# Attention: the row sums of a head's first 8 key tiles on GpSimd instead of TensorE, and the final products two steps later

## The chip, the cores and the metric

One Trainium2 chip; the kernel runs on 8 of its cores at once, each with half of the rows of one of four batch items. The time is that of the slowest core, in microseconds on the device. The median of 3 runs of the kernel before is 752.48 us (750.17 to 807.78).

## The reference, cut to what matters

A layer of cross attention (16 heads of 64, 1024 queries and 1601 keys per batch item) with a residual, then a feed-forward block whose inputs and weights are rounded blockwise to FP4 values. The change is in the softmax of the attention:

```python
a = jnp.einsum('bmhd,bnhd->bhmn', qw, kw) / jnp.sqrt(jnp.float32(QSIZE))
a = jnp.where(key_mask[:, None, None, :], a, -jnp.inf)
a = jax.nn.softmax(a, axis=-1)
o = jnp.einsum('bhmn,bnhd->bmhd', a, vw).reshape(B, M, HEADS * KSIZE)
return o @ Wo + bo
```

The kernel computes exp(score - max) unnormalised, multiplies it by the values, sums it over the keys, and divides at the end. To keep float32 precision with TensorE's faster float32r format, each exponent is held as a rounded part (`p_hi`) and a remainder (`p_lo`).

## The kernel before, in words

Each core runs four stages: the projections of keys, values and queries (`project`), the attention (`attend`, from about 212 to 572 us), the output projection, and the feed-forward block. In `attend` a core has 512 query rows. The keys of a head are 13 tiles of 128; a *step* is one tile, numbered e = 13 h + t over all 16 heads. Scores are held with keys on partitions and the 512 queries along the row.

The order on every engine is written out by hand, in loops over the steps, and engines meet by counting semaphores. TensorE in step e:

1. The first item of `beside[e]`, if there is one.
2. `scores(e + 2)`: two matmuls (L709, L710) into one of three score banks.
3. `weigh_high(e)`: values by the rounded exponents (L720).
4. The other items of `beside[e]`.
5. `weigh_low` of tile e - 2 (of the last two tiles of a head one step behind them, by `low_at`): L728 sums the rounded exponents over the keys, by a stationary matrix `sum_only` with ones in its last two columns, and L729 weighs the remainders, with the ones that stand beside the values summing them. Both add up in `l_bank`, 66 rows.

The items beside the steps come from `plan`. The maximum of the scores is needed before a head begins, so each head has 13 items "max", one per step: 12 products of 512 keys by 128 queries (L749) and one of the tails, four short matmuls (L753). Those of head h+1 stand at tiles 5 to 12 of head h-1 and 0 to 4 of head h. VectorE reduces each from one of two shared banks `c_bank` (L836, L839). The maxima are joined (L855), rounded (`max_high`, L859) and their remainder made (`max_low`, L863); "turn_max", at step `TURN_AT` = 6, turns them on TensorE (L757), VectorE copies them out (L843), and a DMA places them as rows of the next head's queries.

"out" is the end of a head: at step `OUT_AT` of the following head, TensorE multiplies the copied sums `o_raw` and `o_low` by small matrices (L761, L762, four pairs, float32 with two passes each), which joins the two parts and turns them, queries to partitions. VectorE takes the reciprocal of the sums (L846) and multiplies (L848), and GpSimd adds the bias (L641). The copies are ScalarE's, L809 behind the exponents of tile 2 and L803 behind those of tile 3.

ScalarE computes two exponents of each score tile: L794 writes `p_hi` (ring of 8), L796 overwrites the scores with the full exponent. VectorE subtracts (L827) to get `p_lo` (ring of 5). VectorE's order in a step is: `low(e)`, `max_high` at step 5, the items of `beside[e]`, `join_max` at step 4, `max_low` at step 5. GpSimd does little in this stage: it sets up constants and adds 16 biases. SP issues the loads of the heads ahead.

Of the kernel before, what the change touches and what calls it, by code (L numbers as in the profile page):

```python
# [522 lines left out]
def attend(nc, q_parts, k_parts, v_parts, mask, bv, wo, o_all, wo_raw):  # L523
# [4 lines left out]


    TILES = HEADS * KT  # L530
    AHEAD = 2
# [5 lines left out]
    HEAD_RING = 3  # L537
    UNITS_END, TURN_AT, OUT_AT = 5, 6, 3
    ROW = DH + 2

    plan = [[] for _ in range(TILES)]
# [20 lines left out]
    with ExitStack() as ctx:  # L562
# [10 lines left out]
        o_raw = [m.sb(f"o_raw{i}", [P, SEQ]) for i in range(2)]  # L573
        o_low = [m.sb(f"o_low{i}", [P, SEQ]) for i in range(2)]
        inv = m.sb("inv", [P, XT])
        pmax = m.sb("pmax", [P, XT, CUT + 1])
# [3 lines left out]
        ident = m.sb("ident", [P, P])  # L580
        halves = m.sb("halves", [P, ROW])
        sum_only = m.sb("sum_only", [P, ROW], F32R)
        bv_all = m.sb("bv_all", [P, FEATS])
# [10 lines left out]
        max_placed = [m.sem(f"max_placed{i}") for i in range(HEAD_RING)]  # L594
        scored, hi_made, exped, lo_made = (m.sem(n) for n in ("scored", "hi_made", "exped", "lo_made"))
        hi_weighed, lo_weighed = m.sem("hi_weighed"), m.sem("lo_weighed")
# [13 lines left out]
        def out_use(h):  # L610
            return use_of("out", h)

        @block.gpsimd
        def _(pool):
            make_identity(nc, pool, ident, consts)
            pool.wait_ge(consts, 2)

            for par in range(HEAD_RING):
                for query in (query_b, query_c):
                    nc.gpsimd.memset(query[par][DH:P, :].bitcast(F32), 0.0).then_inc(q_cleared, 1)  # L620
                pool.wait_ge(q_cleared, 2 * par + 2)
                for query in (query_b, query_c):
                    nc.gpsimd.memset(query[par][MASK_ROW:MASK_ROW + 1, :].bitcast(F32), 1.0).then_inc(q_ready, 1)
                pool.wait_ge(q_ready, 2 * par + 2)
                if par == 0:

                    nc.gpsimd.memset(halves[:, DH:ROW], 0.0).then_inc(consts, 1)
                    nc.gpsimd.tensor_tensor(halves[:, 0:DH], ident[:, 0:DH], ident[:, DH:P], ALU.add
                                            ).then_inc(consts, 1)
                    nc.gpsimd.memset(sum_only[:, 0:DH].bitcast(F32), 0.0).then_inc(consts, 1)  # L630
                    nc.gpsimd.memset(sum_only[:, DH:ROW].bitcast(F32), 1.0).then_inc(consts, 1)
                nc.gpsimd.memset(val[par][:, :, 2 * DH:].bitcast(F32), 1.0).then_inc(consts, 1)
                pool.wait_ge(consts, 7 + par)

            def add_bias(h):

                if h == 0:
                    pool.wait_ge(bv_loaded, 16)
                pool.wait_ge(c_freed, out_use(h) + 1)
                rows = o_all[:, :, h * DH:(h + 1) * DH]  # L640
                nc.gpsimd.tensor_tensor(rows, rows, bv_all[:, h * DH:(h + 1) * DH].unsqueeze(1)  # L641
                                        .to_broadcast([P, XT, DH]), ALU.add).then_inc(o_biased, 1)

            for h in range(HEADS - 1):
                add_bias(h)
            add_bias(HEADS - 1)
# [52 lines left out]
        def _(pe):  # L699
# [23 lines left out]
            def weigh_low(e):  # L723
                h, t = divmod(e, KT)
                if t == 0 and h >= 1:
                    pe.wait_ge(l_copied, h)
                pe.wait_ge(lo_made, e + 1)
                nc.tensor.matmul(l_bank[0:ROW, :], sum_only[:], p_hi[e % HI_RING][:], start=(t == 0), stop=False)  # L728
                nc.tensor.matmul(l_bank[0:ROW, :], val[h % HEAD_RING][:, t, DH:DH + ROW], p_lo[e % LO_RING][:],  # L729
                                 start=False, stop=(t == KT - 1)).then_inc(lo_weighed, 1)  # L730

            def shared(use, kind, h, what):
# [8 lines left out]
                if kind == "out":  # L741
                    pe.wait_ge(o_copied, h + 1)
                    pe.wait_ge(l_copied, h + 1)
                if use >= C_RING:
                    pe.wait_ge(c_freed, use - C_RING + 1)
# [12 lines left out]
                else:  # L758
                    for qt in range(XT):
                        rows, at = slice(qt * P, (qt + 1) * P), qt * ROW  # L760
                        nc.tensor.matmul(bank[:, at:at + ROW], o_raw[h % 2][:, rows], halves[:], start=True, stop=False)  # L761
                        last = nc.tensor.matmul(bank[:, at:at + ROW], o_low[h % 2][0:ROW, rows],  # L762
                                                ident[0:ROW, 0:ROW], start=False, stop=True)
                last.then_inc(c_filled, 1)

            for item in first_work:
                if item[1] == "turn_max":
                    pe.wait_ge(consts, 9)
                shared(*item)
# [19 lines left out]
        def _(act):  # L789
            def exponent(e):  # L790
                act.wait_ge(scored, e + 1)
                if e >= HI_RING:
                    act.wait_ge(lo_weighed, e - HI_RING + 1)
                nc.scalar.activation(p_hi[e % HI_RING][:], s_bank[e % S_RING][:], ACT.Exp, scale=DH ** -0.5  # L794
# [718 lines left out]
```

## Time and profile before

| | |
|---|---|
| median of 3 runs | 752.48 us |
| the profiled execution: its own time, and span of its slowest core | 753.66 us, 751.7 us |
| spans of the 8 cores | 742.2 to 751.7 us |
| mean granted TensorE clock of the cores | 0.945 to 0.954 |
| busy over the whole span: TensorE, VectorE, ScalarE, GpSimd | 89%, 78%, 47%, 29% |
| L728, the sums that the change touches | 208 matmuls, 395 ns each in the record |

A matmul's recorded duration reaches from its start to its modelled end. Matmuls overlap, so the price of one is the distance between two starts. In the timeline a row is: start in us from the span's start, duration in us, engine, line, operation, output<-inputs, and in brackets how long the engine was idle before it and who released it. PE is TensorE, PEld its weight loads, DVE is VectorE, ACT ScalarE and POOL GpSimd. "x2" on the rows of L761 and L762 counts two passes of one float32 matmul.

### The profile page before, as it was taken

What the parts mean: (1) busy time and instruction counts of PE and PEld (TensorE: products, weight loads), DVE (VectorE), ACT (ScalarE), POOL (GpSimd) and SP (SyncE); (2) the same over time, 40 slices, a digit from 0 to 9 for tenths busy, and PEclk for the clock granted to TensorE, in tenths of its full rate; (3) what the DMA queues carried; (4) which work ended last, traced back from release to release, by engine and by line L of the source; (5) the groups of instructions that cost most, each with busy time, mean ns of one, the idle gap of its engine ahead of it and who ended that gap; (6) DMA issues with size and microseconds to landing.
All of it is one profiled execution on the core that took longest, in us unless ns stands there. A gap on an engine that the chain in (4) does not pass through costs nothing. (4 is left out here: it accounts for less than half of the span.)

```text
span 751.7 us, 9451 instructions; the slowest of 8 cores (742.2 to 751.7 us)
## 1 busy us (share of the span) xinstructions
PE 668.1 (89%) x3212; PEld 536.7 (71%) x3212; DVE 586.7 (78%) x1013; ACT 350.2 (47%) x632; POOL 216.0 (29%) x206
## 2 busy tenths in 40 slices
PE   4889798979936999999999999999998866799997
PEld 4788676867813677777777777777776655689996
DVE  2499899999856988888888888888855388977665
ACT  3333122232311677777777677777785322223221
POOL 1027566725360000000000000000001652776652
PEclk9999899999975999999999999999998997899999
DMA  8877977676669956676555555566032000000001
GB/s 226 227 207 199 285 239 241 267 255 234 224 172 210 161 119 140 139 140 140 121 116 121 114 124 117 127 139 140 2 113 70 1 0 1 0 1 1 1 1 57
DMA packets 63315, 97.61 MB, mean 130 GB/s; under 512 B 5921, under 2 KB 42914, under 8 KB 63266
## 3 DMA queue, kind: packets, MB, share of 16 engines
q1 hardware_dynamic: 61042, 88.34, 46.5%
q0 software_dynamic: 2224, 8.65, 4.1%
q8 instruction: 26, 0.43, 0.3%
q14 instruction: 23, 0.19, 0.1%
HBM read 64.92 MB, written 32.00 MB: 129 GB/s over the span
## 5 line engine op out<-in xcount | busy, mean ns | idle before, releaser
L794 ACT ACTIVATE att_p_hi<-att_s_bank 128x512 fp32r<-128x512 f32 x208 | 124.2, 597 | 113.5 <-PE att_s_bank L710 112.5
L836 DVE TENSOR_REDUCE att_pmax<-att_c_bank 128x1 f32<-128x512 f32 x192 | 131.1, 687 | 28.2 <-PE att_c_bank L749 24.1
L827 DVE TENSOR_TENSOR att_p_lo<-att_s_bank,att_p_hi 128x512 fp32r<-128x512 f32 x208 | 141.9, 682 | 12.4 <-ACT att_s_bank L796 11.9
L796 ACT ACTIVATE att_s_bank<-att_s_bank 128x512 f32<-128x512 f32 x208 | 124.0, 596 | 0.0
L641 POOL TENSOR_TENSOR kept_o_all<-kept_o_all,att_bv_all 128x256 f32<-128x256 f32 x16 | 11.7, 734 | 337.8 <-DVE kept_o_all L848 337.8
L749 PE MATMUL att_c_bank<-att_key_b,att_query_c 128*128 128x512 f32 x192 | 80.0, 424 | 14.3 <-DMA att_query_c<-dram_q_parts 11.8
L709 PE MATMUL att_s_bank<-att_query_a,att_key_a 128*128 128x512 f32 x208 | 86.4, 415 | 5.7 <-DMA att_query_b<-att_nmax_rows 4.9
L710 PE MATMUL att_s_bank<-att_query_b,att_key_b 128*128 128x512 f32 x208 | 82.6, 397 | 0.0
L729 PE MATMUL att_l_bank<-att_p_lo,att_val 128*66 128x512 f32 x208 | 82.1, 395 | 0.0
L728 PE MATMUL att_l_bank<-att_p_hi,att_sum_only 128*66 128x512 f32 x208 | 82.1, 395 | 0.0
L720 PE MATMUL att_o_bank<-att_p_hi,att_val 128*128 128x512 f32 x208 | 81.8, 393 | 0.0
L303 POOL TENSOR_TENSOR proj_a<-proj_a,proj_magic 128x1024 f32<-128x1024 f32 (+1 forms) x19 | 39.9, 2098 | 106.1 <-DVE proj_magic L473 106.1
L749 PEld LDWEIGHTS att_c_bank<-att_key_b,att_query_c 128*128 128x128 f32 x192 | 37.5, 196 | 36.0 <-DMA att_query_c<-dram_q_parts 12.7
L345 PE MATMUL proj_obank<-proj_ctx_hi,proj_w_hi 128*128 128x400 f32 (+1 forms) x112 | 41.6, 371 | 12.3 <-DVE proj_stage L491 10.4
L709 PEld LDWEIGHTS att_s_bank<-att_query_a,att_key_a 128*128 128x128 f32 x208 | 39.6, 190 | 14.7 <-issue 6.4
L720 PEld LDWEIGHTS att_o_bank<-att_p_hi,att_val 128*128 128x128 f32 x208 | 39.2, 188 | 9.2
L345 PE MATMUL proj_obank<-proj_w_hi,proj_ctx_hi 128*128 128x512 f32 x104 | 42.7, 411 | 3.0 <-DVE proj_stage L489 2.5
L710 PEld LDWEIGHTS att_s_bank<-att_query_b,att_key_b 128*128 128x128 f32 x208 | 39.6, 191 | 7.1
L404 ACT ACTIVATE proj_stage<-proj_obank,proj_bk 128x400 fp32r<-128x400 f32 (+1 forms) x32 | 18.8, 593 | 53.9 <-DMA dram_k_parts<-proj_stage 52.7
L729 PEld LDWEIGHTS att_l_bank<-att_p_lo,att_val 128*66 128x66 f32 x208 | 28.3, 136 | 19.5
L345 PE MATMUL proj_obank<-proj_w_lo,proj_ctx_hi 128*128 128x512 f32 x104 | 41.8, 402 | 0.0
L345 PE MATMUL proj_obank<-proj_w_hi,proj_ctx_lo 128*128 128x512 f32 x104 | 41.4, 398 | 0.0
(212 smaller groups left out, 1490.5 us busy)
## 6 DMA issues: line engine op xcount, KB each, us to landing
dram_v_parts<-proj_stage SPq DMA_DIRECT2D x26, 512.0 KB, 3.6
att_val<-dram_v_parts SPq DMA_DIRECT2D x16, 832.0 KB, 8.8
att_key_a<-dram_k_parts SPq DMA_DIRECT2D x32, 400.5 KB, 7.3
dram_k_parts<-proj_stage SPq DMA_DIRECT2D x24, 400.0 KB, 5.4
att_key_b<-dram_k_parts SPq DMA_DIRECT2D x16, 400.5 KB, 4.7
proj_a<-in_w_gate_up POOLq DMA_DIRECT2D x11, 512.0 KB, 7.2
dram_q_parts<-proj_stage SPq DMA_DIRECT2D x8, 512.0 KB, 2.8
att_query_a<-dram_q_parts SPq DMA_DIRECT2D x32, 128.0 KB, 7.2
```

The costliest lines, as they stand in the source:

```text
L303: nc.gpsimd.tensor_tensor(slot, slot, mag, ALU.add).then_inc(snapped, 1)
L345: last = nc.tensor.matmul(bank[:, 0:n], lhs, rhs, start=(k == 0 and s == v == 0), stop=(k == DK - 1 and s == 1))
L709: nc.tensor.matmul(bank[:], key_a[par][:, keys], query_a[par][:], start=True, stop=False)
L710: nc.tensor.matmul(bank[:], key_b[par][:, keys], query_b[par][:], start=False, stop=True).then_inc(scored, 1)
L720: nc.tensor.matmul(o_bank[h % O_RING][:], val[h % HEAD_RING][:, t, 0:2 * DH], p_hi[e % HI_RING][:], start=(t == 0), stop=(t == KT - 1)).th ...
L728: nc.tensor.matmul(l_bank[0:ROW, :], sum_only[:], p_hi[e % HI_RING][:], start=(t == 0), stop=False)
L729: nc.tensor.matmul(l_bank[0:ROW, :], val[h % HEAD_RING][:, t, DH:DH + ROW], p_lo[e % LO_RING][:], start=False, stop=(t == KT - 1)).then_in ...
L749: last = nc.tensor.matmul(bank[:], query_c[par][:, qt * P:(qt + 1) * P], key_b[par][:, c * WIDE:(c + 1) * WIDE], start=True, stop=True)
L794: nc.scalar.activation(p_hi[e % HI_RING][:], s_bank[e % S_RING][:], ACT.Exp, scale=DH ** -0.5).then_inc(hi_made, 1)
L796: nc.scalar.activation(s_bank[e % S_RING][:], s_bank[e % S_RING][:], ACT.Exp, scale=DH ** -0.5).then_inc(exped, 1)
L827: nc.vector.tensor_tensor(p_lo[e % LO_RING][:], s_bank[e % S_RING][:], p_hi[e % HI_RING][:].bitcast(F32), ALU.subtract).then_inc(lo_made, 1)
L836: nc.vector.tensor_reduce(pmax[:, qt, c:c + 1], bank[:], AX.X, ALU.max).then_inc(c_freed, 1)
```

## The change

Three things change in `attend`, and nothing outside it.

- GpSimd adds up the rounded exponents of a head's tiles 0 to 7 in `acc`, in 7 additions of 128x512, each behind ScalarE's L794 of its tile. L728 stays for tiles 8 to 12.
- The final products get one more float32 matmul for each of their four blocks of queries: the block of `acc` as the stationary operand by two columns of ones, added to the two sum columns.
- `OUT_AT` goes from 3 to 5.

ScalarE must now also wait, before it overwrites one of the first 8 tiles' `p_hi`, until GpSimd has added it.

```diff
-    UNITS_END, TURN_AT, OUT_AT = 5, 6, 3
+    UNITS_END, TURN_AT, OUT_AT = 5, 6, 5
+    POOLED = 8
     ROW = DH + 2
+
+    def summed_by(h, t):
+
+        return POOLED * h + max(t + 1, 2)
...
-            for h in range(HEADS - 1):
-                add_bias(h)
+            for h in range(HEADS):
+                for t in range(1, POOLED):
+                    e = h * KT + t
+                    pool.wait_ge(hi_made, e + 1)
+                    if t == 1:
+                        if h >= 2:
+
+                            pool.wait_ge(c_filled, out_use(h - 2) + 1)
+                        nc.gpsimd.tensor_tensor(acc[h % 2][:], p_hi[(e - 1) % HI_RING][:].bitcast(F32),
+                                                p_hi[e % HI_RING][:].bitcast(F32), ALU.add).then_inc(summed, 2)
+                    else:
+                        pool.wait_ge(summed, summed_by(h, t - 1))
+                        nc.gpsimd.tensor_tensor(acc[h % 2][:], acc[h % 2][:], p_hi[e % HI_RING][:].bitcast(F32),
+                                                ALU.add).then_inc(summed, 1)
+                if h > 0:
+                    add_bias(h - 1)
             add_bias(HEADS - 1)
...
                 pe.wait_ge(lo_made, e + 1)
-                nc.tensor.matmul(l_bank[0:ROW, :], sum_only[:], p_hi[e % HI_RING][:], start=(t == 0), stop=False)
+                if t >= POOLED:
+                    nc.tensor.matmul(l_bank[0:ROW, :], sum_only[:], p_hi[e % HI_RING][:], start=False, stop=False)
                 nc.tensor.matmul(l_bank[0:ROW, :], val[h % HEAD_RING][:, t, DH:DH + ROW], p_lo[e % LO_RING][:],
-                                 start=False, stop=(t == KT - 1)).then_inc(lo_weighed, 1)
+                                 start=(t == 0), stop=(t == KT - 1)).then_inc(lo_weighed, 1)
...
                     pe.wait_ge(l_copied, h + 1)
+                    pe.wait_ge(summed, summed_by(h, POOLED - 1))
...
-                        last = nc.tensor.matmul(bank[:, at:at + ROW], o_low[h % 2][0:ROW, rows],
-                                                ident[0:ROW, 0:ROW], start=False, stop=True)
+                        nc.tensor.matmul(bank[:, at:at + ROW], o_low[h % 2][0:ROW, rows], ident[0:ROW, 0:ROW],
+                                         start=False, stop=False)
+                        last = nc.tensor.matmul(bank[:, at + DH:at + ROW], acc[h % 2][:, rows], ones[:],
+                                                start=False, stop=True)
...
                 if e >= HI_RING:
-                    act.wait_ge(lo_weighed, e - HI_RING + 1)
+                    before = e - HI_RING
+                    act.wait_ge(lo_weighed, before + 1)
+                    if before % KT < POOLED:
+
+                        act.wait_ge(summed, summed_by(*divmod(before, KT)))
```

Two places in the order show what the table `plan` makes of `OUT_AT`. The first is TensorE from the last matmul of step 4 of a head to the turning of the maxima at step 6. Before:

```order
1095 L729 MATMUL att_l_bank<-att_p_lo,att_val 66x512
1096 L749 MATMUL att_c_bank<-att_key_b,att_query_c 128x512
1097 L709 MATMUL att_s_bank<-att_query_a,att_key_a 128x512
1098 L710 MATMUL att_s_bank<-att_query_b,att_key_b 128x512
1099 L720 MATMUL att_o_bank<-att_p_hi,att_val 128x512
1100 L728 MATMUL att_l_bank<-att_p_hi,att_sum_only 66x512
1101 L729 MATMUL att_l_bank<-att_p_lo,att_val 66x512
1102 L757 MATMUL att_c_bank<-att_ident,att_nmax_parts 8x128
```

The maximum product (L749) opens step 5, and five matmuls stand between it and the turning (L757). Now, in the same place (L754 is the weighing of the remainders, L787, L788 and L790 the final products, of which the last of four threes is shown, L733 and L734 the scores, L744 the values, L775 the maximum product, L783 the turning):

```order
1078 L787 MATMUL att_c_bank<-att_halves,att_o_raw 128x66
1079 L788 MATMUL att_c_bank<-att_ident,att_o_low 128x66
1080 L790 MATMUL att_c_bank<-att_ones,att_acc 128x2
1081 L733 MATMUL att_s_bank<-att_query_a,att_key_a 128x512
1082 L734 MATMUL att_s_bank<-att_query_b,att_key_b 128x512
1083 L744 MATMUL att_o_bank<-att_p_hi,att_val 128x512
1084 L775 MATMUL att_c_bank<-att_key_b,att_query_c 128x512
1085 L754 MATMUL att_l_bank<-att_p_lo,att_val 66x512
1086 L783 MATMUL att_c_bank<-att_ident,att_nmax_parts 8x128
```

The final products have taken the first place of step 5, the maximum product has gone behind `weigh_high`, and one matmul is left between it and the turning.

The second is VectorE from the joining of the maxima at step 4 to the copy of the turned ones. Before:

```order
357 L855 TENSOR_REDUCE att_nmax<-att_pmax 128x4
358 L827 TENSOR_TENSOR att_p_lo<-att_s_bank,att_p_hi 128x512
359 L859 CAST att_nmax_parts<-att_nmax 128x4
360 L836 TENSOR_REDUCE att_pmax<-att_c_bank 128x1
361 L863 TENSOR_TENSOR att_nmax_parts<-att_nmax,att_nmax_parts 128x4
362 L827 TENSOR_TENSOR att_p_lo<-att_s_bank,att_p_hi 128x512
363 L843 COPY att_nmax_rows<-att_c_bank 8x128
```

Now (L859 is here the subtraction that was L827, L891 the rounding, L878 and L880 the reciprocal and the multiplication of the final products, L868 the reduction, L895 the remainder of the maxima, L875 the copy):

```order
355 L887 TENSOR_REDUCE att_nmax<-att_pmax 128x4
356 L859 TENSOR_TENSOR att_p_lo<-att_s_bank,att_p_hi 128x512
357 L891 CAST att_nmax_parts<-att_nmax 128x4
358 L878 RECIPROCAL att_inv<-att_c_bank 128x4
359 L880 TENSOR_TENSOR kept_o_all<-att_c_bank,att_inv 128x4x64
360 L868 TENSOR_REDUCE att_pmax<-att_c_bank 128x1
361 L895 TENSOR_TENSOR att_nmax_parts<-att_nmax,att_nmax_parts 128x4
362 L859 TENSOR_TENSOR att_p_lo<-att_s_bank,att_p_hi 128x512
363 L875 COPY att_nmax_rows<-att_c_bank 8x128
```

The reciprocal and the multiplication now stand between the rounding of the maxima and their remainder, which waited for neither before.

## Rows read from the trace of the kernel before

**Rows 1.** Windows, two stretches: bounds, length, PE, PEld, DVE, ACT, POOL busy, clock, DMA, GB/s

```profile
350.00:370.00 20.00, 19.84 (x97) 14.73 (x96) 16.39 (x32) 14.27 (x28) 0.74 (x1) 1.00 0.60 127
550.00:570.00 20.00, 18.64 (x90) 13.32 (x89) 9.60 (x16) 15.54 (x30) 0.74 (x1) 1.00 0.10 38
```

**Rows 2.** Waits: who waited for whom, us in total, times, the longest

```profile
DVE att_inv L846 <- PE att_c_bank L762: 30.3, 16, 3.9
PEld att_c_bank L761 <- ACT att_o_raw L803: 10.0, 15, 1.1
```

**Rows 3.** Timeline of TensorE, final products of two heads, then steps 2 to 6 of one

```profile
392.48 0.44 PE L761 MATMUL att_c_bank<-att_halves,att_o_raw 128*128 128x66 f32 x2
...
412.29 0.40 PE L728 MATMUL att_l_bank<-att_p_hi,att_sum_only 128*66 128x512 f32 x1
412.53 0.39 PE L729 MATMUL att_l_bank<-att_p_lo,att_val 128*66 128x512 f32 x1
413.07 0.44 PE L761 MATMUL att_c_bank<-att_halves,att_o_raw 128*128 128x66 f32 x2 [0.15 <-ACT att_o_raw L803]
...
414.69 0.39 PE L762 MATMUL att_c_bank<-att_ident,att_o_low 66*128 66x66 f32 x2
414.88 0.48 PE L709 MATMUL att_s_bank<-att_query_a,att_key_a 128*128 128x512 f32 x1
415.20 0.40 PE L710 MATMUL att_s_bank<-att_query_b,att_key_b 128*128 128x512 f32 x1
...
419.16 0.40 PE L729 MATMUL att_l_bank<-att_p_lo,att_val 128*66 128x512 f32 x1
419.40 0.27 PE L757 MATMUL att_c_bank<-att_ident,att_nmax_parts 128*8 128x128 f32 x1
```

**Rows 4.** Timeline of ScalarE, the two exponents behind those scores

```profile
415.63 0.60 ACT L794 ACTIVATE att_p_hi<-att_s_bank 128x512 fp32r<-128x512 f32 x1 [1.65 <-PE att_s_bank L710]
416.12 0.59 ACT L796 ACTIVATE att_s_bank<-att_s_bank 128x512 f32<-128x512 f32 x1
```

**Rows 5.** Lines of the weight loads: busy us, mean ns, idle before

```profile
L762 PEld LDWEIGHTS att_c_bank<-att_ident,att_o_low 66*128 66x128 f32 x128 | 19.4, 191 | 0.0
```

**Rows 6.** Timeline of VectorE, steps 3 to 6

```profile
415.11 0.18 DVE L846 RECIPROCAL att_inv<-att_c_bank 128x4 f32<-128x4 f32 x1 [1.75 <-PE att_c_bank L762]
415.33 0.42 DVE L848 TENSOR_TENSOR kept_o_all<-att_c_bank,att_inv 128x256 f32<-128x256 f32 x1
...
418.55 0.68 DVE L836 TENSOR_REDUCE att_pmax<-att_c_bank 128x1 f32<-128x512 f32 x1
419.15 0.15 DVE L863 TENSOR_TENSOR att_nmax_parts<-att_nmax,att_nmax_parts 128x4 f32<-128x4 f32 x1
419.22 0.68 DVE L827 TENSOR_TENSOR att_p_lo<-att_s_bank,att_p_hi 128x512 fp32r<-128x512 f32 x1
```

**Rows 7.** Timeline of GpSimd and VectorE, where both work (other stages)

```profile
133.54 2.43 POOL L305 TENSOR_TENSOR kept_gu_grid<-proj_a,proj_magic 128x1024 bf16<-128x1024 f32 x1
134.02 0.63 DVE L489 TENSOR_TENSOR proj_stage<-proj_obank,proj_stage 128x512 fp32r<-128x512 f32 x1
640.33 3.09 POOL L961 TENSOR_TENSOR ffn_scaled<-kept_gu_grid,kept_gu_scale 128x512 f32<-128x512 bf16 x3
642.47 1.36 DVE L1428 TENSOR_TENSOR kept_hidden<-kept_hidden,ffn_peak 128x384 f32<-128x384 f32 x1
644.70 1.01 POOL L1300 TENSOR_TENSOR kept_hidden<-kept_hidden,ffn_magic 128x384 f32<-128x384 f32 x1 [1.28 <-DVE ffn_magic L1434]
645.79 1.01 POOL L1302 TENSOR_TENSOR kept_hidden<-kept_hidden,ffn_magic 128x384 f32<-128x384 f32 x1
645.31 0.44 DVE L1421 TENSOR_SCALAR ffn_scale<-ffn_peak 128x24 f32<-128x24 f32 x1
646.12 0.71 DVE L1426 TENSOR_SCALAR ffn_peak<-ffn_inv 128x24 f32<-128x24 f32 x1
```

**Rows 8.** Windows, four stretches of 4 us behind the attention; columns as in rows 1

```profile
612.00:616.00 4.00, 0.43 (x2) 0.01 (x1) 3.86 (x5) 0.00 (x0) 1.55 (x1) 1.00 0.00 0
616.00:620.00 4.00, 1.51 (x7) 1.31 (x8) 2.40 (x2) 0.35 (x1) 3.20 (x3) 0.67 0.00 0
620.00:624.00 4.00, 3.51 (x12) 3.11 (x11) 3.66 (x6) 0.84 (x2) 0.00 (x0) 0.50 0.00 0
656.00:660.00 4.00, 1.86 (x11) 1.55 (x11) 3.58 (x7) 1.19 (x2) 3.68 (x5) 1.00 0.00 0
```

More of the change, by code:

```diff
@@ L574, in attend @@
         o_low = [m.sb(f"o_low{i}", [P, SEQ]) for i in range(2)]
+        acc = [m.sb(f"acc{i}", [P, SEQ]) for i in range(2)]
         inv = m.sb("inv", [P, XT])
@@ L581, in attend @@
         halves = m.sb("halves", [P, ROW])
+        ones = m.sb("ones", [P, 2])
         sum_only = m.sb("sum_only", [P, ROW], F32R)
@@ L594, in attend @@
         max_placed = [m.sem(f"max_placed{i}") for i in range(HEAD_RING)]
-        scored, hi_made, exped, lo_made = (m.sem(n) for n in ("scored", "hi_made", "exped", "lo_made"))
+        scored, hi_made, exped, lo_made, summed = (
+            m.sem(n) for n in ("scored", "hi_made", "exped", "lo_made", "summed"))
         hi_weighed, lo_weighed = m.sem("hi_weighed"), m.sem("lo_weighed")
@@ L625, in _ @@
                 if par == 0:
+                    nc.gpsimd.memset(ones[:], 1.0).then_inc(consts, 1)
                     nc.gpsimd.memset(halves[:, DH:ROW], 0.0).then_inc(consts, 1)
@@ L632, in _ @@
                 nc.gpsimd.memset(val[par][:, :, 2 * DH:].bitcast(F32), 1.0).then_inc(consts, 1)
-                pool.wait_ge(consts, 7 + par)
+                pool.wait_ge(consts, 8 + par)
             def add_bias(h):
@@ L767, in _ @@
                 if item[1] == "turn_max":
-                    pe.wait_ge(consts, 9)
+                    pe.wait_ge(consts, 10)
                 shared(*item)
```

## The prediction

> **What bounds the kernel now.** I read the busy time by stretch first, for the attention is where the change lies. In a stretch inside it TensorE is busy 19.84 of 20 us, VectorE 16.39, ScalarE 14.27 and GpSimd 0.74, at a granted clock of 1.00 [rows 1]. So TensorE sets the pace there, VectorE is second with some 18% free, and GpSimd is idle. In the last two heads, which have no maximum products beside them, VectorE falls to 9.60 and ScalarE rises to 15.54. The table of waits, read next, shows where the order of a head costs something: VectorE stands 30.3 us in 16 waits for the final products of a head (L762), and TensorE's weight loads 10.0 us in 15 waits for the copy that these need (L803) [rows 2]. The first costs nothing by itself, since VectorE is ahead. The second is partly on TensorE's path.
>
> The timeline of one head gives the prices. TensorE starts one 512-column matmul every 0.23 us (412.29, 412.53) [rows 3]. The final products begin at 413.07, where 412.76 would have been the next slot: 0.31 us of waiting. Their 16 passes last to 414.88, so one pass is 1.81 / 16 = 0.113 us and a pair of passes 0.226. The first score matmul behind them takes 0.32, and the scores reach ScalarE 0.43 us after the second one's start (415.20 to 415.63) [rows 3, 4].
>
> In a head I count tiles t and steps t alike; UNITS_END, TURN_AT and OUT_AT are steps of that count.
>
> **What leaves TensorE.** 8 x 16 = 128 sum matmuls (L728) go, 0.232 us each where TensorE sets the pace: 1.86 us per head.
>
> **What comes to TensorE.** Four fp32 matmuls per head, with a 128x128 block of the partial sums as the stationary operand and 2 columns moving. No row has this form. The nearest is L762, also fp32, also with a load of 128 weight columns, and 66 columns moving: 0.226 us for its two passes. Its passes follow each other at 0.113 us though 66 columns are few, and its weight loads are 0.19 us long [rows 5], so I take the load to be the bound and the price to be the same, 4 x 0.226 = 0.90 us per head. Bounds: zero if the loads hid behind neighbours wholly, and 4 x 0.32 = 1.28 if each was like the row at 414.88.
>
> **What moving the final products does at their old place.** By step 5 both copies (L803, L809) lie two steps back, so the 0.31 us go. Per head: -1.86 + 0.90 - 0.31 = **-1.27 us**.
>
> **What it does at the new place.** This is the step that I hold to be decisive. The order now is final products, two score matmuls, L720, the first maximum product of head h+2, one weighing matmul, and then the turning of the maxima of head h+1 (L757). That turning waits for VectorE's L863. VectorE is in order, and before L863 it has the reciprocal and the multiplication of the final products and the reduction of that same maximum product. Until now the product stood at the head of step 5, 1.16 us and five matmuls ahead of the turning: TensorE went on at 419.40, one slot behind 419.16, with no wait [rows 3]. Now it stands two matmuls ahead. I lay the step out from S, the start of the second score matmul (415.20 in the old row).
> - TensorE: L720 at S+0.23, the maximum product at S+0.46, the weighing at S+0.69; ready for the turning at S+0.92.
> - VectorE: the reduction starts 0.43 later, S+0.89, and L863 follows it by 0.60 (418.55 to 419.15), at S+1.49 [rows 6]. By then the reciprocal and multiplication (0.22 + 0.42) are long done.
> - L863 takes 0.15 and TensorE answers 0.10 later (419.40): S+1.74. That alone is a new wait of 0.82 us.
>
> **GpSimd's adds come on top.** Seven adds of 128x512 per head. Rows of the same operation on GpSimd: 1.01 us at 384 columns, 2.43 at 1024 [rows 7]; in between, 1.01 + 0.2 x 1.42 = 1.29 us, and 0.08 between two that wait for each other. 7 x 1.37 = 9.6 us of a head of 20, so GpSimd keeps up; no buffer waits for it, since tile 7's is needed again eight tiles later.
>
> What do they do to VectorE? L489 has the very form of L827 (one operand from PSUM, one from SBUF) and takes 0.63 us beside a running L305: not slowed. But L1421, 24 columns wide, takes 0.44 and ends at 645.75, 0.04 behind the end of GpSimd's L1300 (645.71), and L1426 at 646.83 stands likewise behind L1302 (646.80). L1428, which has both inputs in SBUF, takes 1.36 and ends 0.41 behind the end of GpSimd's three L961 (643.42), about as long as it needs [rows 7]. A small operation from SBUF waits for GpSimd's operation to end and slips in before the next.
>
> L863 has both inputs in SBUF. Where is GpSimd then? ScalarE's rounded exponent of tile 7 starts at S+0.43 and lasts 0.60 [rows 4], so the last add starts at S+1.11 and ends at S+2.40. (The sixth add does not delay it: tile 6's exponent is made before the final products, 2.7 us ahead.) L863 wants to start at S+1.49, inside it. It ends at about S+2.44, the turning starts at S+2.54, and TensorE has waited **1.62 us**. L859, which also reads SBUF, is held too, but VectorE has nothing to do then before the final products arrive. L827 and L836 are not held.
>
> The Trainium skill (GPSIMD Engine Reference, section Performance versus the Vector engine) puts a two-input elementwise operation at about 2.6 cycles per element of a 1.2 GHz clock, by which the add is an estimated 1.11 us in place of 1.29, the wait 1.44, and the total 13 x 0.18 = 2.3 us lower. The rows of this kernel decide: 1.01 us at 384 columns against the 0.83 of that rule.
>
> **The sum.** The new wait needs the turning and a maximum product of head h+2 in one head, and final products ahead of them: heads 1 to 13. Each is -1.27 + 1.62 = +0.35 us, +4.5 in all. Head 0 has three maximum products per step in steps 0 to 4, where VectorE (4 x 0.60 = 2.4 us a step) is the slower, so it gains only from steps 5 to 9, 5 x 0.23, and pays some 0.4 for a held L863: -0.8. Head 14 has no maximum product at step 5, so no wait; its last five steps fall to ScalarE's pace (two exponents, 0.98 us a step against 1.16 now), so it saves 3 x 0.23 + 5 x 0.18 + 0.31 - 0.90 = 1.0, less 0.2 for the turning: -0.8. Head 15: 8 x 0.18 + 0.31 - 0.90: -0.85. The final products of head 15 itself: +0.9. Total +4.5 - 0.8 - 0.8 - 0.85 + 0.9 = **+3.0 us**.
>
> The profiled execution took 753.66 us (span 751.7), 1.2 above the median 752.48 of the runs. 753.66 + 3.0 = 756.7; against the median, 755.5. VectorE keeps up: in the steps that lose a matmul TensorE needs 5 x 0.23 = 1.16 us and VectorE 1.20, four steps in a row before the six-matmul steps come back, 0.2 us in all, less than its lead. I take it as nothing; without that lead it is 13 x 0.2 = 2.6 us.
>
> **Rivals.**
> - *L863 is not held.* The hold was seen with wider tiles than 128x4. The wait is then 0.82, a head -0.45, the sum 13 x -0.45 - 1.6 - 0.4 (head 0's hold) = -7.8: 744.7. Against it: L1421 is small as well (24 columns). 20%.
> - *No wait at the turning.* If the answer path had slack that I don't see, only -1.27 per head stays: 13 x -1.27 - 1.6 - 0.4 = -18.5: 734. Against it: the order leaves L863 behind the reduction. 8%.
> - *The clock falls (slower).* Place: steps 5 and 6, where 24 sparse passes (2.7 us, most of it loading), 0.9 us of matmuls and 1.6 us of waiting now follow each other. Where TensorE had run 0.43 of 4 us, the granted clock fell from 1.00 to 0.67 and then 0.50, that is from 2.4 to 1.2 GHz; where it had run 1.86 of 4 us, it stayed at 1.00 [rows 8]. My case is busier than the second. It decides from the first head in which the clock falls; at half the clock half of the work of the time is left over, so 4 us of it per head cost 2 us, 13 x 2 = 26: 781.5. 12%. The Trainium skill (TensorE: Matmul & The Clock Gate, section Part 1) says that the throttled state is the default and that activity releases it; by that rule, too, this spot is the one at risk.
> - *The change doesn't take the load off*, because VectorE or ScalarE is the bound: speaks against it that both are under 17 of 20 us busy [rows 1].
>
> **How the numbers follow.** The forecast, 755.5, has 55%. Its own range is 750 to 764: the fp32 matmuls' upper end adds 16 x 0.38 = 6.1 and VectorE's lead 2.6; of their lower end, 16 x -0.90 = -14, I count a third, since their load rows are full length. 744.7 has 20%, 734 8%, 781.5 12%, and 5% are small things within 2%. 742 to 767 leaves out the two outer rivals, 20%, and takes in the rest with the widths above. About 2%, 15 us, is what a measurement of this kernel tells from no change: faster than 737.4 9%, slower than 767.5 14%, within 77%.
>
> **What would show each step.** (1) 80 sum matmuls, 128 fewer; a pair of passes with the partial sums every 0.23 us. (2) No wait of TensorE for L803. (3) A wait of TensorE or its loads at the turning for L863 of 1.5 to 1.7 us, 13 times, some 21 us; 0.8 would be the first rival. (4) L863 lasting 0.9 to 1.1 us instead of 0.15, ending with GpSimd's add. (5) Adds of 1.3 us; L827 and L836 at 0.68 as now. (6) The granted clock at 1.00 from 270 to 570 us. A head of 20.6 us (392.48 to 413.07 [rows 3]) should become 20.9. Wrong would make it: adds well over 1.3 us, which lengthen the wait one for one, or an exponent of tile 7 that comes after L863.

## The result, and the profile after

The changed kernel takes 757.96 us (median of 8 runs) against 753.31 for the kernel before (8 runs); the ratio is 1.006, 95% interval 1.0036 to 1.0083. It is a little slower, and the forecast (755.5 against a median of 752.48, a ratio of 1.004, range 742 to 767) holds it. Two runs of the changed kernel, 776.98 and 783.17, fell in a state in which the cores of one die run at a lower clock whatever the kernel; the ratio leaves them out. The profiled execution took 756.71 us, 3.05 more than the one of before; I had worked out 3.0. That agreement is partly luck, as the steps will show.

By the ratio, which is the better measure of the whole kernel, the difference is some 4.5 us. In the two profiled executions the attention alone, from its first matmul to its last final product, grew from 349.5 to 352.4 us on the mean of the 8 cores, which is 3.0 us. Some 1.5 us of the whole difference therefore lie outside the attention, where nothing was changed, and no experiment explains them. On the two slowest cores these outer parts cancel: that of the changed kernel enters the attention 2.4 us earlier and needs 2.5 us more behind it.

Windows of the slowest core, columns as in rows 1:

```profile
350.00:370.00 20.00, 18.65 (x94) 14.16 (x94) 17.20 (x32) 13.91 (x27) 9.01 (x8) 1.00 0.60 125
370.00:390.00 20.00, 18.65 (x90) 14.44 (x88) 15.83 (x30) 12.47 (x25) 7.56 (x8) 0.91 0.50 109
```

TensorE has come from 19.84 busy of 20 us [rows 1] to 18.65: it now waits more than 1 us in 20. GpSimd has gone from 0.74 to 9.01. The second row has a granted clock of 0.91, which no such stretch of the kernel before had.

The waits (who waited for whom, us in total, times, the longest):

```profile
DVE att_inv L878 <- PE att_c_bank L790: 27.3, 16, 4.7
PEld att_c_bank L783 <- DVE att_nmax_parts L895: 25.0, 15, 1.8
PE att_c_bank L783 <- DVE att_nmax_parts L895: 18.0, 14, 1.4
PEld att_s_bank L733 <- DVE att_p_lo L859: 8.1, 39, 0.6
```

The wait for ScalarE's copy ahead of the final products [rows 2] is gone from the table. In its place stands the turning of the maxima (L783) waiting for the remainder (L895).

One head of TensorE, on the slowest core, from the last weighing of step 4 to the scores of step 6:

```profile
414.61 0.40 PE L754 MATMUL att_l_bank<-att_p_lo,att_val 128*66 128x512 f32 x1
414.84 0.34 PE L787 MATMUL att_c_bank<-att_halves,att_o_raw 128*128 128x66 f32 x2
...
417.24 0.33 PE L790 MATMUL att_c_bank<-att_ones,att_acc 128*128 128x2 f32 x2
417.44 0.48 PE L733 MATMUL att_s_bank<-att_query_a,att_key_a 128*128 128x512 f32 x1
417.75 0.40 PE L734 MATMUL att_s_bank<-att_query_b,att_key_b 128*128 128x512 f32 x1
...
418.46 0.39 PE L754 MATMUL att_l_bank<-att_p_lo,att_val 128*66 128x512 f32 x1
420.20 0.27 PE L783 MATMUL att_c_bank<-att_ident,att_nmax_parts 128*8 128x128 f32 x1 [1.35 <-DVE att_nmax_parts L895]
```

The final products start one slot (0.23 us) behind the weighing, with no wait. Their 24 passes take 414.84 to 417.44, 2.60 us. The turning could have started at 418.69 and starts at 420.20: 1.51 us. VectorE and GpSimd in the same time:

```profile
415.57 0.53 DVE L891 CAST att_nmax_parts<-att_nmax 128x4 fp32r<-128x4 f32 x1
417.62 0.18 DVE L878 RECIPROCAL att_inv<-att_c_bank 128x4 f32<-128x4 f32 x1 [1.52 <-PE att_c_bank L790]
...
418.66 0.69 DVE L868 TENSOR_REDUCE att_pmax<-att_c_bank 128x1 f32<-128x512 f32 x1 [0.40 <-PE att_c_bank L775]
419.26 0.88 DVE L895 TENSOR_TENSOR att_nmax_parts<-att_nmax,att_nmax_parts 128x4 f32<-128x4 f32 x1
420.07 0.68 DVE L859 TENSOR_TENSOR att_p_lo<-att_s_bank,att_p_hi 128x512 fp32r<-128x512 f32 x1
```

```profile
418.86 1.26 POOL L666 TENSOR_TENSOR att_acc<-att_acc,att_p_hi 128x512 f32<-128x512 f32 x1 [1.39 <-ACT att_p_hi L826]
```

The last add runs from 418.86 to 420.12. The remainder, 128x4 elements, begins at 419.26 and ends at 420.14, 0.02 behind the add; it had 0.15 us before [rows 6]. TensorE goes on 0.06 later.

The clock, on the same core in an earlier head (columns: bounds, length, PE busy, granted clock, DMA, GB/s):

```profile
374.00:376.00 2.00, 1.70 (x10) 1.00 0.61 151
376.00:378.00 2.00, 0.95 (x3) 0.77 0.04 8
378.00:380.00 2.00, 2.00 (x6) 0.50 0.01 2
380.00:382.00 2.00, 2.00 (x9) 0.88 0.00 0
```

It falls to 0.50, the 1.2 GHz level, at the end of the wait at the turning (377.05 here), and comes back within some 4 us. I measured the distance from one turning to the next on all 8 cores. Behind the first heads, one of the kernel before is 20.58 to 20.67 us. One of the changed kernel is 20.81 to 20.89, but where the clock falls it is 22.1 to 22.3, 1.4 more (in the last period 20.4 and 20.5 instead of 19.1). The clock falls 17 times on the 8 cores: twice on five of them, the slowest included, three times on two and once on one. Where it falls more than once on a core, five or six heads lie between.

### The profile page after: what moved, and what is told of

Its sections match the earlier page's. It is cut to its first block and busy times, and to the rows that moved or that the text cites. A ratio compares the mean times of both kernels' runs of the same rounds, so it can differ in the third digit from the quotient of the medians.

```text
span 754.9 us, 9692 instructions; the slowest of 8 cores (748.0 to 754.9 us)
## 1 busy us (share of the span) xinstructions
PE 655.4 (87%) x3212; PEld 533.2 (71%) x3212; DVE 597.9 (79%) x1013; ACT 346.5 (46%) x632; POOL 358.5 (47%) x319
## 5 line engine op out<-in xcount | busy, mean ns | idle before, releaser
L859 DVE TENSOR_TENSOR att_p_lo<-att_s_bank,att_p_hi 128x512 fp32r<-128x512 f32 x208 | 141.8, 682 | 11.5 <-ACT att_s_bank L828 10.2
L868 DVE TENSOR_REDUCE att_pmax<-att_c_bank 128x1 f32<-128x512 f32 x192 | 130.5, 684 | 22.0 <-PE att_c_bank L775 20.4
L666 POOL TENSOR_TENSOR att_acc<-att_acc,att_p_hi 128x512 f32<-128x512 f32 x96 | 122.7, 1279 | 41.7 <-ACT att_p_hi L826 37.3
L733 PE MATMUL att_s_bank<-att_query_a,att_key_a 128*128 128x512 f32 x208 | 88.6, 426 | 5.3 <-DMA att_query_b<-att_nmax_rows 4.6
L775 PE MATMUL att_c_bank<-att_key_b,att_query_c 128*128 128x512 f32 x192 | 81.2, 430 | 13.7 <-DVE att_key_b L906 10.7
L662 POOL TENSOR_TENSOR att_acc<-att_p_hi 128x512 f32<-128x512 f32 x16 | 20.7, 1294 | 145.9 <-issue 120.4
L734 PE MATMUL att_s_bank<-att_query_b,att_key_b 128*128 128x512 f32 x208 | 83.3, 401 | 0.0
L754 PE MATMUL att_l_bank<-att_p_lo,att_val 128*66 128x512 f32 x208 | 82.6, 397 | 0.0
L744 PE MATMUL att_o_bank<-att_p_hi,att_val 128*128 128x512 f32 x208 | 82.4, 396 | 0.0
L775 PEld LDWEIGHTS att_c_bank<-att_key_b,att_query_c 128*128 128x128 f32 x192 | 38.2, 199 | 36.1 <-DMA att_query_c<-dram_q_parts 11.2
L733 PEld LDWEIGHTS att_s_bank<-att_query_a,att_key_a 128*128 128x128 f32 x208 | 40.0, 192 | 20.2 <-DVE att_p_lo L859 8.1
L744 PEld LDWEIGHTS att_o_bank<-att_p_hi,att_val 128*128 128x128 f32 x208 | 39.6, 191 | 9.5
L734 PEld LDWEIGHTS att_s_bank<-att_query_b,att_key_b 128*128 128x128 f32 x208 | 40.3, 194 | 5.4
L345 PE MATMUL proj_obank<-proj_ctx_lo,proj_w_hi 128*128 128x400 f32 (+1 forms) x112 | 39.4, 352 | 0.0
```

Source lines behind the costliest of these rows:

```text
L345: last = nc.tensor.matmul(bank[:, 0:n], lhs, rhs, start=(k == 0 and s == v == 0), stop=(k == DK - 1 and s == 1))
L666: nc.gpsimd.tensor_tensor(acc[h % 2][:], acc[h % 2][:], p_hi[e % HI_RING][:].bitcast(F32), ALU.add).then_inc(summed, 1)
L733: nc.tensor.matmul(bank[:], key_a[par][:, keys], query_a[par][:], start=True, stop=False)
L734: nc.tensor.matmul(bank[:], key_b[par][:, keys], query_b[par][:], start=False, stop=True).then_inc(scored, 1)
L744: nc.tensor.matmul(o_bank[h % O_RING][:], val[h % HEAD_RING][:, t, 0:2 * DH], p_hi[e % HI_RING][:], start=(t == 0), stop=(t == KT - 1)).th ...
L775: last = nc.tensor.matmul(bank[:], query_c[par][:, qt * P:(qt + 1) * P], key_b[par][:, c * WIDE:(c + 1) * WIDE], start=True, stop=True)
```

## The experiments

Each kernel was timed against the kernel before on its own chip, in 3 rounds where nothing else is said. "The head" is the distance between two turnings at the full clock: 20.62 us in the kernel before and 20.83 in the changed one.

**The move alone.**

```diff
 (the kernel before)
-    UNITS_END, TURN_AT, OUT_AT = 5, 6, 3
+    UNITS_END, TURN_AT, OUT_AT = 5, 6, 5
```

> The kernel before with OUT_AT = 5 alone, no sums on GpSimd. My theory: the new place of the final products makes the turning of the maxima wait because VectorE comes late to the remainder (0.82 us by the prediction's layout), and the old wait of 0.31 us goes: a head of 20.62 us becomes about 21.1, in 13 heads +6.6 us, 760. VectorE's remainder stays at 0.15 us, since GpSimd is idle. Rival, that only the hold by GpSimd makes the wait: the turning does not wait, -0.31 us in 15 heads, 749. Open, and to be seen here: whether the granted clock falls inside the attention, as it does twice on each core of the changed kernel.

753.56 us, ratio 1.000 (0.9988 to 1.0012); the head is 20.74.

```profile
416.31 0.39 PE L729 MATMUL att_l_bank<-att_p_lo,att_val 128*66 128x512 f32 x1
417.09 0.27 PE L757 MATMUL att_c_bank<-att_ident,att_nmax_parts 128*8 128x128 f32 x1 [0.39 <-DVE att_nmax_parts L863]
```

The wait at the turning is there with GpSimd idle, so the order makes it. But it is 0.55 us (416.54 to 417.09), not 0.82: I had forgotten that L728 still stands between the product and the turning in this kernel, 0.23 us. Neither side of the expectation is met; the head is +0.12 and not +0.5. Moving the final products trades the old wait, 0.31 us and 0.10 more that the first pass behind it took, for another of 0.55. The clock stays at 1.00: no long head on any core.

**The sums alone.**

```diff
 (the changed kernel)
-    UNITS_END, TURN_AT, OUT_AT = 5, 6, 5
+    UNITS_END, TURN_AT, OUT_AT = 5, 6, 3
```

> The change with OUT_AT back at 3: the sums on GpSimd, the final products at their old place. TensorE's own work per head falls by 1.86 us and rises by the measured 0.79, to 19.55. The turning then stands five matmuls behind the maximum product; VectorE alone would be 0.12 us late, but GpSimd's sixth add, which I place until about 1.75 us behind the maximum product's start, holds the remainder: a wait of about 0.6 us, a head of 20.2, 747. Rival without a hold: 19.7 us a head, 739. Rival that GpSimd beside VectorE slows the whole head: 753 or more.

777.09 us, ratio 1.032 (1.029 to 1.034): by far worse than either theory had it. The head is 22.0. Timelines of one head, TensorE, VectorE, GpSimd:

```profile
420.00 0.39 PE L754 MATMUL att_l_bank<-att_p_lo,att_val 128*66 128x512 f32 x1
420.78 0.44 PE L787 MATMUL att_c_bank<-att_halves,att_o_raw 128*128 128x66 f32 x2 [0.40 <-ACT att_o_raw L835]
...
427.02 0.40 PE L754 MATMUL att_l_bank<-att_p_lo,att_val 128*66 128x512 f32 x1
429.27 0.27 PE L783 MATMUL att_c_bank<-att_ident,att_nmax_parts 128*8 128x128 f32 x1 [1.85 <-DVE att_nmax_parts L895]
```

```profile
427.04 0.77 DVE L891 CAST att_nmax_parts<-att_nmax 128x4 fp32r<-128x4 f32 x1
427.73 0.68 DVE L868 TENSOR_REDUCE att_pmax<-att_c_bank 128x1 f32<-128x512 f32 x1
428.33 0.88 DVE L895 TENSOR_TENSOR att_nmax_parts<-att_nmax,att_nmax_parts 128x4 f32<-128x4 f32 x1
```

```profile
426.51 2.68 POOL L666 TENSOR_TENSOR att_acc<-att_acc,att_p_hi 128x512 f32<-128x512 f32 x2 [0.32 <-ACT att_p_hi L826]
```

Two adds run back to back, 426.51 to 429.19. The rounding of the maxima (L891) is held by the first of them, until 427.81; the reduction starts late by that; and the remainder is held by the second, to 429.21. TensorE waits 2.02 us at the turning, and 0.55 ahead of the final products, since with L728 gone it reaches ScalarE's copy sooner. The 19.55 of my expectation still held the old wait. Without it TensorE's own work is 20.62 - 0.41 - 1.86 + 0.89 = 19.24 us (the terms stand in the section on why the prediction was right); with 2.02, with 0.55 and with the 0.10 of a first pass behind a wait that is 21.9, against 22.0 measured. I had counted one hold, where VectorE is not idle behind the first of two.

One to three heads per core are 1.15 us longer still, and here the clock falls at another place than in the changed kernel (columns as there):

```profile
400.00:402.00 2.00, 2.00 (x17) 1.00 1.10 195
402.00:404.00 2.00, 2.00 (x9) 0.51 1.18 294
```

The first scores behind the final products of this head start at 401.46, and its turning only at 407.23. In the middle of the attention the clock falls 52 times on the 8 cores, each time within the last final products or at most 0.8 us behind them, so the long wait at the turning has no part in it. What stands ahead of it is the wait of 0.55 us and the 24 passes. Most of these falls lengthen no head, as the wait at the turning takes up what TensorE loses.

**One add fewer.**

```diff
 (the changed kernel)
-    POOLED = 8
+    POOLED = 7
```

> The change with 7 tiles summed by GpSimd instead of 8, final products at step 5. The last add is then that of tile 6, whose exponent is made before the final products, so no add runs when VectorE wants the remainder. By my theory the remainder takes 0.15 us again, the wait falls from 1.5 to about 0.8, TensorE has one sum matmul more (0.23): a head of 20.83 becomes 20.4, 13 heads -6, about 751. Rival, that the remainder is slow for another reason than the running add (its operands, its place behind the reduction): the wait stays at 1.5, a head is 21.06, 761.

747.56 us, ratio 0.993 (0.991 to 0.995). The head is 20.30, *shorter* by 0.53, with one matmul more on TensorE. Lines: busy us, mean ns, idle before and releasers:

```profile
L783 PE MATMUL att_c_bank<-att_ident,att_nmax_parts 128*8 128x128 f32 x16 | 4.5, 279 | 9.7 <-DVE att_nmax_parts L895 8.5 <-issue 1.2
L895 DVE TENSOR_TENSOR att_nmax_parts<-att_nmax,att_nmax_parts 128x4 f32<-128x4 f32 x16 | 2.4, 151 | 0.0
```

With no add running the remainder takes 0.15 us, at the same place behind the same reduction, and the idle time at the turning falls from 18.0 to 8.5 us. It is the running add that holds it. No head is long on any core.

**The remainder first on VectorE.**

```diff
 (the changed kernel)
                     max_high(h + 1)
+                    max_low(h + 1)
                 for item in beside[e]:
                     shared(*item)
                 if t == UNITS_END - 1 and h + 1 < HEADS:
                     join_max(h + 1)
-                if t == UNITS_END and h + 1 < HEADS:
-                    max_low(h + 1)
```

> The change with one line moved on VectorE: at step 5 the remainder of the maxima follows their rounding at once, ahead of the final products' reciprocal, where VectorE is idle anyway. It still waits for GpSimd's adds, but ends some 2 us before the turning is due. By my theory the wait at the turning is gone, a head falls from 20.83 to 19.3 in 13 heads, and the kernel to about 737; if the falls of the clock inside the attention came from that wait they go too, and it is 735. Rival, that VectorE (1.20 us a step against TensorE's 1.16) becomes the bound: the wait turns up at the scores and a head stays above 19.8, 745.

737.41 us, ratio 0.979 (0.976 to 0.981), as the theory said, 20.5 us below the changed kernel. No head is long. The head is 19.55, not the expected 19.3, and so 0.3 above TensorE's own work of 19.24: the wait at the turning is gone, but a smaller one is left just behind it.

```profile
L895 DVE TENSOR_TENSOR att_nmax_parts<-att_nmax,att_nmax_parts 128x4 f32<-128x4 f32 x16 | 2.6, 162 | 0.6
L783 PEld LDWEIGHTS att_c_bank<-att_ident,att_nmax_parts 128*8 128x8 f32 x16 | 1.4, 84 | 3.0 <-issue 1.3 <-DVE att_nmax_parts L895 0.4
```

The remainder follows the rounding, which is still held (0.48 us on average), in the gap between two adds, while VectorE would be idle.

The wait that is left, in the line of waits and on TensorE:

```profile
PEld att_c_bank L775 <- DVE att_nmax_rows L875: 7.4, 14, 0.5
310.91 0.40 PE L754 MATMUL att_l_bank<-att_p_lo,att_val 128*66 128x512 f32 x1
311.36 0.50 PE L775 MATMUL att_c_bank<-att_key_b,att_query_c 128*128 128x512 f32 x1
311.69 0.40 PE L733 MATMUL att_s_bank<-att_query_a,att_key_a 128*128 128x512 f32 x1
```

Its weights wait for VectorE's copy of the turned maxima (L875). The maximum product then starts 0.45 us behind the matmul ahead of it instead of 0.23, and the next one 0.33 behind it: 0.3 us a head.

**The turning later.**

```diff
 (the changed kernel)
-    UNITS_END, TURN_AT, OUT_AT = 5, 6, 5
+    UNITS_END, TURN_AT, OUT_AT = 5, 7, 5
```

> The change with the turning of the maxima at step 7 instead of 6. If the held remainder cost only the turning's own wait (1.5 us), it would be gone: a head of 19.4, 738. My theory now says that the hold costs VectorE's time as such, since VectorE is in order: the subtraction of tile 6 follows it, and the scores of tile 9 wait for that. Laid out from the second score matmul behind the final products, the remainder ends at +2.40, the subtraction at +3.1, and the scores could start at +2.1: 1.0 us a head stay, at the scores instead of the turning, a head of 20.4, 749.

749.39 us, ratio 0.993 (0.989 to 0.996); the head is 20.4, both as the in-order theory said. Timelines of core 1:

```profile
419.71 0.39 PE L754 MATMUL att_l_bank<-att_p_lo,att_val 128*66 128x512 f32 x1
420.32 0.27 PE L783 MATMUL att_c_bank<-att_ident,att_nmax_parts 128*8 128x128 f32 x1 [0.22 <-DVE att_nmax_parts L895]
420.92 0.51 PE L733 MATMUL att_s_bank<-att_query_a,att_key_a 128*128 128x512 f32 x1 [0.33 <-DVE att_p_lo L859]
```

```profile
419.37 0.90 DVE L895 TENSOR_TENSOR att_nmax_parts<-att_nmax,att_nmax_parts 128x4 f32<-128x4 f32 x1
420.19 0.68 DVE L859 TENSOR_TENSOR att_p_lo<-att_s_bank,att_p_hi 128x512 fp32r<-128x512 f32 x1
```

TensorE still waits 0.38 us at the turning (419.94 to 420.32), and then 0.57 us more, since the scores (420.92) need the subtraction that stands behind the held remainder. A wait put later in TensorE's order does not free the engine that is late.

**Without the four added products** (1 round). The products with GpSimd's sums are left out, so the sums lack the first 8 tiles' rounded exponents.

```diff
 (the changed kernel)
-                        nc.tensor.matmul(bank[:, at:at + ROW], o_low[h % 2][0:ROW, rows], ident[0:ROW, 0:ROW],
-                                         start=False, stop=False)
-                        last = nc.tensor.matmul(bank[:, at + DH:at + ROW], acc[h % 2][:, rows], ones[:],
+                        last = nc.tensor.matmul(bank[:, at:at + ROW], o_low[h % 2][0:ROW, rows], ident[0:ROW, 0:ROW],
                                                 start=False, stop=True)
```

> The change without the four float32 matmuls that bring GpSimd's sums into the final products (left out of the computation: the first 8 tiles' rounded exponents are missing from the sums). Everything else stays, the late maximum product and the held remainder too. The four matmuls have 0.79 us by the distance of starts (24 passes in 2.60 us, 16 in 1.81), so a head falls from 20.83 to 20.04, about 744 by 13 heads. The clock: in the change it falls in about one head of six. If the wait of 1.5 us at the turning is enough for that, it still falls; if it takes the longer row of sparse passes ahead of the wait as well, it stays at 1.00.

740.8 us, ratio 0.981 (0.971 to 0.990). The head is 19.94, 0.89 below 20.83, where the distances gave 0.79. The reason is in the 16 passes:

```profile
528.60 0.33 PE L787 MATMUL att_c_bank<-att_halves,att_o_raw 128*128 128x66 f32 x2
530.30 0.48 PE L733 MATMUL att_s_bank<-att_query_a,att_key_a 128*128 128x512 f32 x1
```

With no wait ahead of them they take 1.70 us, not the 1.81 of the kernel before, and 2.60 - 1.70 = 0.90. The wait at the turning is unchanged:

```profile
PE att_c_bank L783 <- DVE att_nmax_parts L893: 18.0, 14, 1.4
```

No head shows the clock's fall. So the same wait behind 16 passes does not bring it down, behind 24 it does, in about one head of seven; 24 passes with the shorter wait behind them of the seven tiles do not, but with 0.55 us of waiting ahead of them, in the sums alone, they do.

**More tiles on GpSimd**, with the remainder first.

```diff
 (the kernel with the remainder first)
-    POOLED = 8
+    POOLED = 10      # ten_tiles
+    POOLED = 13      # all_tiles
```

> The version with the remainder first, with 10 tiles summed by GpSimd instead of 8. TensorE's own work per head is 19.55 - 2 x 0.23 = 19.09. VectorE has 1.20 us of work in each step whose pace is now 1.16, ten in a row; it idles 1.5 us at the final products, which takes that up. A head of 19.1, 6 us less than 737.4: 731. Rival, that VectorE or a further hold by the longer row of adds is already the limit: 19.5 or more, 737.

> The version with the remainder first, with all 13 tiles of a head summed by GpSimd. TensorE's own work per head is 19.55 - 5 x 0.23 = 18.40. VectorE's is 13 x 0.60 + 12 x 0.60 and 1.6 for the small operations, 16.6, and the holds; GpSimd's 12 x 1.36 + 0.82 = 17.1. If TensorE stays the bound, 18.4 a head and 721. I expect VectorE's in-order holds to show: the 13 steps at 1.20 against 1.16 and the rounding and the remainder held by adds that now run nearly all the time; 18.7 a head, 726. Rival: GpSimd falls behind, the ring of 8 rounded exponents fills, ScalarE waits for sums, a head above 19.5, 738 or more.

Ten tiles: 735.23 us, ratio 0.973 (0.965 to 0.982), the four runs from 730 to 739; the head is 19.1 as expected. By the time alone (731 was expected) ten tiles can't be told from eight; the shorter head shows the gain. All 13: 726.44 us, ratio 0.962 (0.955 to 0.969), the head 18.5 on every core. It lies between the two bounds that I gave, 18.4 and 18.7.

```profile
350.00:370.00 20.00, 19.95 (x101) 15.14 (x99) 18.73 (x36) 16.16 (x31) 17.48 (x15) 1.00 0.61 131
```

TensorE is busy 19.95 of 20 us; what it still waits is the 0.3 us a head behind the turning, as with the remainder first. VectorE (18.73 of 20) and GpSimd (17.48) are now close behind. In the end something new shows, the final products of the last head waiting 3.9 us for the last adds:

```profile
L787 PE MATMUL att_c_bank<-att_halves,att_o_raw 128*128 128x66 f32 x128 | 26.4, 289 | 3.9 <-POOL att_acc L666 3.9
```

**Eight tiles in the last head only.**

```diff
 (all 13 tiles)
+    LAST_POOLED = 8
+    def pooled(h):
+        return POOLED if h < HEADS - 1 else LAST_POOLED
...
-                for t in range(1, POOLED):
+                for t in range(1, pooled(h)):
```

(and `pooled(h)` in the three other places where `POOLED` counts tiles)

> The version with all 13 tiles on GpSimd, but 8 in the last head, where TensorE waits 3.9 us at the very end for GpSimd's last adds. Sum matmuls of tiles 8 to 12 come back there (5 x 0.23 = 1.2 us, of which ScalarE's pace in the last head hides most) and the wait of 3.9 us goes: about -3 us, 723 to 724. Rival, that the wait at the end only changes its releaser (ScalarE's copy, some 0.8 us behind): -1 at most beyond noise, 726.

723.89 us, ratio 0.960 (0.955 to 0.964). TensorE's wait for GpSimd at the end is gone from the profile, but the ratio's interval overlaps that of all 13 tiles, and the two ran on different chips, so whether these 3 us are real is not settled. Both beat the kernel before by some 4%.

## Why the prediction was right

By its own steps, where TensorE sets the pace:

- *128 sum matmuls less.* Right: 80 remain, and heads differ by 0.23 us per matmul taken away (19.55, 19.1, 18.5 for 8, 10, 13 tiles, the last with 0.1 lost elsewhere).
- *Four fp32 matmuls more, 0.90 us per head.* 0.89 by leaving them out. The distances, 2.60 - 1.81 [rows 3] = 0.79, say too little, since the 16 passes of the kernel before stand behind a wait. My choice of L762's row was close.
- *The old wait of 0.31 goes.* Right, by the timeline, but it was sized too small: with it go the 0.10 us that the first pass behind it took longer, 0.41 in all. The move alone bears this out: -0.41 + 0.55 is +0.14, and the head is +0.12.
- *The new wait at the turning, 1.62 us.* 1.51. The mechanism is shown from both sides: without the add 0.15 us for the remainder (seven tiles), and without the remainder's place behind the final products no wait (the remainder first). The 0.11 between is made of small pieces. TensorE answers 0.06 behind the remainder where I had 0.10, read off a row in which it had not waited; the add of this row took 1.26 and not 1.29; and TensorE and VectorE were 0.02 off my layout. The Trainium skill's estimate for the add, 1.11 us (GPSIMD Engine Reference, section Performance versus the Vector engine), is lower than the 1.28 of the 96 adds here; the row of the neighbour was the better guide.
- *A head +0.35.* 0.21, which makes 13 x 0.14 = 1.8 us too much. The terms as measured give -1.86 + 0.89 - 0.41 + 1.51 = +0.13. The 0.08 left fits the new waits of the scores' weight loads for VectorE's subtraction (39 in the table, none in that of the kernel before), the lead of VectorE that I had taken as nothing; no experiment isolates it.
- *The clock stays at 1.00* (point 6 of what would show it). Wrong. This was the rival with 12%, and it came in part: the clock fell in two heads of the slowest core, 1.4 us each, and 17 times on the 8 cores, 3.0 us on their mean, where the rival had it in every head and 26 us. The Trainium skill (TensorE: Matmul & The Clock Gate, section Part 1) says that activity releases the throttle; the windows of this case agree so far, with falls only where passes with little in them and a wait stand next to each other.
- *The ends.* From the last turning to the last final product 28.36 us became 26.96 to 27.31, and the period before it 20.4 became 19.1 on six cores. That is 2.6 us less, where I had 0.75 (-0.8 - 0.85 + 0.9). Head 0, for which I had -0.8, is 0.3 us shorter on the mean of the cores (32.44 to 32.17 us from the first matmul to the second turning).

So the sum of 3.0 us came out within 0.1 of the attention's growth because heads and ends, together 3.0 us lower than I had them, were made up for by a fall of the clock that I had put into a rival. Without that fall the attention would have come out about as long as before. The mechanism was right: the held remainder makes TensorE wait 1.51 us at the turning and eats up the gain. That the sum was right too, and with it the sign, is luck: two errors cancel.

The experiments' own expectations failed twice at the same kind of place: a matmul forgotten between product and turning (the move alone), and a second hold when VectorE has no idle time behind the first (the sums alone). The small wait behind the turning, which the remainder first left, was not foreseen either.

## What to carry to other kernels

When work moves to GpSimd, look for VectorE's small operations that read only SBUF. In these traces one of 0.15 us lasted until GpSimd's running operation of 1.28 us ended, and VectorE being in order, all behind it was late. Put them where VectorE idles: one line moved turned a change that cost 0.6% into one that gains 2.1%, and opened the way to 4%. And count what stands between a product and the next thing that waits for VectorE's answer to it: moving an unrelated block took that cover away.

## What I had not expected of the hardware

- Both operations of 128x4 elements were held, also L891, a cast from SBUF to SBUF with a single input: 0.48 us on average with 7 to 10 tiles on GpSimd and 0.73 with 13, against 0.16 without. That a cast is held as well I had only guessed, from L1421 and L1426.
- GpSimd's adds were never slowed by it: 1.28 to 1.29 us each on average in all kernels, 8 or 15 of them in 20 us.
- The clock's fall in the middle of dense work. Behind the first head and ahead of the last two it never came with 16 sparse passes, be the wait behind them 1.5 us. With 24 it came with a wait of 1.5 us behind them (17 times on 8 cores) and, more often, with one of 0.55 us ahead of them (52 times), but not with one of 0.8 us behind them alone. What decides in which head it comes is open.
